# A four-block graph network on one core: the degree products go four at a time behind five edge tiles, the self bias products behind tiles 15 to 19

**Trace summary.** One profiled execution on the slowest core, in us unless ns is written; L12 is line 12 of the kernel. 1 busy time (PEld: TensorE's weight loads), 2 busy tenths in 40 slices (PEclk: granted clock), 3 DMA queues, 4 the chain that ended last, 5 costly groups with the idle time before them and its releaser, 6 DMA issues.

```text
span 901.9 us, 13364 instructions
## 1 busy us (share of the span) xinstructions
PE 801.3 (89%) x3565; PEld 597.4 (66%) x3565; DVE 705.4 (78%) x1261; ACT 540.8 (60%) x1024; POOL 278.0 (31%) x230
## 2 busy tenths in 40 slices
PE   2979888899879899978998989989999889999895
PEld 2657455377557668755776867677677766769674
DVE  7999744789975878896798778977789777898635
ACT  3268311556654332645797677876788776875646
POOL 3000377677000000036560067500774018520000
PEclk9889899989979999997999999999999999999998
DMA  5323266587253440418983199831997249851101
GB/s 118 99 87 93 71 195 195 169 263 235 101 168 155 128 127 1 138 54 174 194 199 102 59 215 214 205 105 51 224 215 183 82 114 204 203 129 47 47 3 56
DMA packets 61335, 122.22 MB, mean 136 GB/s; under 512 B 9096, under 2 KB 22698, under 8 KB 61269
## 3 DMA queue, kind: packets, MB, share of 16 engines
q0 software_dynamic: 22096, 52.18, 26.5%
q1 hardware_dynamic: 39173, 69.17, 25.1%
HBM read 105.60 MB, written 15.73 MB: 135 GB/s over the span
## 4 chain that ended last, share of the span: by engine, by line
PE 67%; DVE 18%; ACT 10%; issue 3%; DMA 2%; ACTq 0%; SPq 0%; DVEq 0%
PE ps L1050 16%; PE ps L1027 11%; PE ps L706 10%; PE ps L1089 6%; PE ps L1074 5%; PE ps L806 4%; PE ps L909 3%; PE ps L963 2%; DVE gathered_parts L1704 2%; PE ps L840 2%; PE ps L698 2%; ACT slot_recs L1151 2%; ACT queued L1303 2%; DVE w L1467 2%; DVE st L1746 1%
## 5 line engine op out<-in xcount | busy, mean ns | idle before, releaser
L678 POOL DMA_INDIRECT queued<-node_rows,srci x92 | 146.2, 1589 | 210.8 <-DMA node_rows<-work 154.7
L1050 PE MATMUL ps<-z_parts,onehot_dst 128*125 128x512 f32 x664 | 192.5, 402 | 3.3 <-DVE z_parts L1956 1.5
L1956 DVE SCALAR_TENSOR_TENSOR z_parts<-ps,z_parts 128x512 fp32r<-128x512 f32 x216 | 146.5, 688 | 40.8 <-ACT z_parts L1359 35.6
L706 PE MATMUL ps<-w,xT 128*125 128x512 f32 x660 | 169.1, 409 | 6.0 <-DVE w L1467 4.9
L1359 ACT ACTIVATE z_parts<-ps 128x512 fp32r<-128x512 f32 x216 | 127.8, 598 | 58.5 <-PE ps L1027 53.6
L706 PEld LDWEIGHTS ps<-w,xT 128*125 128x125 f32 x660 | 125.2, 193 | 37.3 <-issue 7.9
L1050 PEld LDWEIGHTS ps<-z_parts,onehot_dst 128*125 128x125 f32 x664 | 117.9, 186 | 47.3 <-issue 20.1
L1027 PE MATMUL ps<-x_parts,gather_lhs 128*128 x408 | 132.5, 406 | 6.7 <-DVE z_parts L1956 5.2
L1027 PEld LDWEIGHTS ps<-x_parts,gather_lhs 128*128 128x128 f32 x408 | 75.7, 190 | 33.3 <-issue 17.0
L1956 DVE SCALAR_TENSOR_TENSOR z_parts<-queued,z_parts 128x512 fp32r<-128x512 f32 x116 | 79.5, 685 | 8.3 <-ACT z_parts L1359 8.2
L672 POOL DMA_INDIRECT gathered<-rel_rows,rowi x75 | 76.3, 1017 | 28.5 <-issue 19.8
(11 more groups left out here) (285 smaller groups left out, 1138.8 us busy)
## 6 DMA issues: line engine op xcount, KB each, us to landing
w_stage<-in_weights SPq DMA_DIRECT2D x88, 256.0 KB, 3.7
onehot_dst<-onehot_rows SPq DMA_DIRECT2D x80, 250.0 KB, 4.9
onehot_rows<-onehot_dst SPq DMA_DIRECT2D x20, 250.0 KB, 2.3
gather_lhs<-edge_src_rows SPq DMA_DIRECT2D x8, 432.0 KB, 8.4
node_rows<-work SPq DMA_DIRECT2D x20, 160.0 KB, 2.0
queued<-node_rows,srci POOLq DMA_INDIRECT x116, 6.5
node_rows<-work SPq DMA_DIRECT2D x20, 90.0 KB, 2.0
rel_rows<-rel_rows_out SPq DMA_DIRECT2D x10, 160.0 KB, 2.0
```

Source lines behind the costliest of these rows:

```text
L678: gp.indirect_dma_start(Q[k % QR][:, :], None, xb_d, row, compute_op=ALU.add)\
L706: mm = pe.matmul(ps[0:R, bank, :], lt[:, a, k, n * R:(n + 1) * R], w[:, b, k, :], start=first and k == 0 and (a, b) == THREE[0], stop=last ...
L1050: mm = pe.matmul(ps[0:R, d, :], S[:, j // SK % SR, j % SK, :], Z[:, g % ZR, a, :], start=False, stop=False, skip_group_check=True)
L1956: v.scalar_tensor_tensor(out=Z[:, g % ZR, LO, :], in0=of, scalar=0.0, in1=Z[:, g % ZR, HI, :].bitcast(F32), op0=ALU.max, op1=ALU.subtract) ...
```

**Timings so far.**

- median of 3 runs: 906.85 us (906.23 to 907.76)
- the profiled execution: 903.61 us, span 901.9 us
- granted TensorE clock, mean: 0.963
- busy: PE, DVE, ACT, POOL: 801.3, 705.4, 540.8, 278.0 us
- loop over the edge tiles of the first block: about 156.8 to 248.6 us of the span

**Task.**

```python
def block_0(x, W_rel, b_rel, W_self, b_self, src, dst, edge_type, node_type):
    xr = einsum('nd,rde->rne', x, W_rel)                    # three relations
    msg = xr[edge_type, src] + b_rel[edge_type]
    agg = segment_sum(msg, dst, num_segments=625)
    xs = einsum('nd,tde->tne', x, W_self)                   # three node types
    h_self = xs[node_type, arange(625)] + b_self[node_type]
    return relu(h_self + agg)
x = layernorm(x + block_0(...))
cnt = segment_sum(ones, dst)                                # in-degree
x = layernorm(x + block_1(x, cnt, ...))                     # 3 layers, agg / max(cnt, 1)
x = layernorm(x + block_2(x, edge_weight, ...))             # 4 layers
x = layernorm(x + block_3(x, cnt, ...))
```

**Patch.** The degree products come four at a time behind tiles 4 to 8, and all that uses them comes four tiles later in the loop. The two self bias products of each node tile come behind tiles 15 to 19, and after the loop a product of zeros on 16 columns closes each bank. The self products of the second and third node type start one tile later and end one tile earlier.

```diff
--- before.py
+++ after.py
@@ -94,8 +94,9 @@
 DEG_AT = 4
 W4_AT, W5_AT, W6_AT, W7_AT = 10, 24, 50, 72
 FIRST_FILL, FILL_STEP = 20, 3
-FILL_AT = [-1] * NT + [21 + j * 48 // 9 for j in range((NREL - 1) * NT)]
+FILL_AT = [-1] * NT + [22 + j * 46 // 9 for j in range((NREL - 1) * NT)]
 FBANK = (7, 5, 6)
+BIAS_AT = 15
 
 
 class Chain:
@@ -845,13 +846,20 @@
                 mm = close(b)
             mm.then_inc(c_done, 1)
 
-            def deg_rows():
-                pe.wait_ge(c_out2, 3)
+            def deg_rows(s):
+                if s == 0:
+                    pe.wait_ge(c_out2, 3)
                 for h in range(2):
-                    for s in range(NT):
-                        mm = pe.matmul(ps[0:DP, 5 + h, 0:313 - h], onef[0:R, 0:DP], TC[0:R, s, 313 * h:313 + 312 * h],
-                                       start=s == 0, stop=s == NT - 1)
-                mm.then_inc(deg_done, 1)
+                    mm = pe.matmul(ps[0:DP, 5 + h, 0:313 - h], onef[0:R, 0:DP], TC[0:R, s, 313 * h:313 + 312 * h],
+                                   start=s == 0, stop=s == NT - 1)
+                if s == NT - 1:
+                    mm.then_inc(deg_done, 1)
+
+            def self_bias(n):
+                pe.wait_ge(small_in, 64)
+                for a in (HI, LO):
+                    pe.matmul(ps[0:R, n, :], TYP[:, n * R:(n + 1) * R], BSELF[:, a, :], start=False, stop=False,
+                              skip_group_check=True)
 
             def deg_columns():
                 pe.wait_ge(dg_made, 1)
@@ -909,20 +917,18 @@
                     mm = pe.matmul(ps[0:R, d, :], S[:, i // SK % SR, i % SK, :], M[:, i % MR, a, :],
                                    start=False, stop=False, skip_group_check=True)
                 mm.then_inc(m_free, 1)
-                if i == DEG_AT:
-                    deg_rows()
-                if i == DEG_AT + 5:
+                if DEG_AT <= i < DEG_AT + NT:
+                    deg_rows(i - DEG_AT)
+                if i == DEG_AT + 9:
                     deg_columns()
+                if BIAS_AT <= i < BIAS_AT + NT:
+                    self_bias(i - BIAS_AT)
                 while done < NREL * NT * KT and FILL_AT[done // KT] - (KT - 1 - done % KT) * 5 // KT <= i:
                     fill(done)
                     done += 1
             assert done == NREL * NT * KT
-            pe.wait_ge(small_in, 64)
             for n in range(NT):
-                for a in (HI, LO):
-                    mm = pe.matmul(ps[0:R, n, :], TYP[:, n * R:(n + 1) * R], BSELF[:, a, :],
-                                   start=False, stop=a == LO)
-                mm.then_inc(agg_done, 1)
+                close(n, R).then_inc(agg_done, 1)
             def x_tile(l, n):
                 pe.wait_ge(xd_made, NT * l + n + 1)
                 transposes(n, H[0:R, n, :])
@@ -1201,7 +1207,7 @@
             for t in range(TE):
                 if t >= AHEAD:
                     m_high(t)
-                if t == DEG_AT + 7:
+                if t == DEG_AT + 11:
                     act.wait_ge(dg_made, 1)
                     nc.scalar.copy(DGR[:, :], DG[:, :]).then_inc(dgr_made, 1)
                 if t == W4_AT:
@@ -1728,15 +1734,15 @@
                     w_low(6, (t - W6_AT - 4) // 2)
                 if t in range(W7_AT + 4, W7_AT + 12, 2):
                     w_low(7, (t - W7_AT - 4) // 2)
-                if t == DEG_AT + 5:
+                if t == DEG_AT + 9:
                     v.wait_ge(deg_done, 1)
                     v.tensor_scalar(DG[:, 0:313], ps[0:DP, 5, 0:313], 1.0, None, ALU.max)
                     v.tensor_scalar(DG[:, 313:N], ps[0:DP, 6, 0:312], 1.0, None, ALU.max).then_inc(dg_made, 1)
-                if t == DEG_AT + 9:
+                if t == DEG_AT + 13:
                     v.wait_ge(dgr_made, 1)
                     v.tensor_tensor(DGR[32:DP, :], DG[32:DP, :], DGR[32:DP, :].bitcast(F32), ALU.subtract)\
                         .then_inc(dgr_made, 1)
-                if t == DEG_AT + 11:
+                if t == DEG_AT + 15:
                     degrees()
             for i in range(NREL * NT):
                 if FILL_AT[i] + MR + 1 >= TE:
```

**Forecast.** In the edge tile loop VectorE was taken to set the pace from 172 to 178 us, TensorE from about 181 us. Gains of 1.2 + 0.5 + 0.7 = 2.4 us gave 904.5 us, 8 times in 10 between 901.6 and 907.2.

**After the run.** About level: a run takes 0.31% more time than it did.

The change makes the kernel slower: 907.29 us, the median of 34 runs, against 904.17 us for 34 runs of the kernel before beside them. The ratio is 1.0031, 95% interval 1.0018 to 1.0044, so about 2.8 us are lost. The forecast started from 906.85 us, the median of the first three of the 34 runs before; that start lies 2.7 us above the median of all. The runs of one kernel range over some 8 to 11 us (901.16 to 909.49 us before, 901.38 to 912.48 us after), so a single execution says little about the total; the traces are read by stretch.

What follows compares the result with a forecast made beforehand.

Steps and rivals of the forecast that it cites:

- Spreading the degree products gains 1.2 us: Edge tile loop, before the self products: VectorE works on during the degree products instead of running dry, 1.2 us gained.
- The self bias fits into TensorE's idle time: Between tiles 15 and 19: the self bias's 2.74 us fits TensorE's idle 2.83 of 6 us, nearly free.
- A busier TensorE keeps its clock, worth 0.7 us: After the half idle stage: busier TensorE may shorten the low clock; 0.7 us counted, a fifth of 3.4 us.
- A shorter end of the loop gains 0.5 us: End of the edge tile loop: VectorE starts behind one short product rather than two, 0.5 us gained.
- The way to a slower kernel that the prediction named: Among the self products: clock falls later, 3.4 us paid again, gains of 1.7 stay, 908.6 us; slower by over 0.2%: 0.12.

**Why the prediction was wrong.**

The prediction was 904.5 us, a gain of 2.4 us on 906.85; measured was a loss of 0.31%, 2.8 us. The main cause is the self bias products behind tiles 15 to 19. With them alone the kernel took 910.11 us against 903.36 us (ratio 1.0058, 1.0036 to 1.0081); with the rest of the change alone it took 900.55 us against 903.36 us (ratio 0.9967, 0.9945 to 0.9988). They have only 3 rows, they occupy TensorE, and the clock stays at half while they run: 13.6 us at half clock after the change, 6.8 us before. That is 6.8 us more at half speed, worth 3.4 us of TensorE's work, in a stretch where TensorE had become the bound. The granted clocks of all executions say the same: over the whole program the median is 78 us at half clock after the change and 70 us before.

**Spreading the degree products gains 1.2 us: right in sign, too small in size.** Alone they brought 3.0 us by the ratio, and 2.9 us of it lie in the loop, which took 85.9 us rather than 88.8 from the first degree product to the first addition behind it. The 1.2 us were counted for the time ahead of the self products, and there they were found: with the degree products alone tile 16 starts 16.3 us behind tile 4 rather than 17.5 (16.1 with the full change), because VectorE works on while the degree products run. This is net of a cost that the prediction put at nothing: from tile 4 to tile 9, with the same products in smaller groups, the loop takes 9.14 us (160.33 to 169.47) where it took 8.54 us (159.93 to 168.47). The rest wasn't foreseen. With the degree products alone the clock came back 1.9 us into the self products rather than 5.4 us into them; by an estimate from these figures that is worth 1.8 us. Whether the spreading brings this about, or only the moment at which the clock falls, isn't shown.

**The self bias fits into TensorE's idle time: this step failed.** The idle 2.83 of 6 us were read from the stage 172 to 178 us at full clock. Only the first pair of bias products ran at that clock (0.72 us by its row); the other four pairs came from 177.58 us on, and the stage from 178 us already showed a clock of 0.59 and TensorE 5.37 of 6.00 us busy in the kernel before. There tile and bias took 1.14 and 1.15 us, 2.29 us together, where the loop before had needed some 1.5 us a tile at VectorE's pace (two tiles from 174.44 to 177.43 us), and VectorE was left waiting (busy 1.98 of 6 us from 184 to 190 us). What looked like idle time was idle only at full clock.

**A busier TensorE keeps its clock, worth 0.7 us: this step failed too, and in sign.** TensorE was busier, 4.93 of 6 us rather than 3.17 from 172 to 178 us and 6.00 of 6 us from 178 to 184 us, and the clock was at half for longer. What was missing is the number of rows. With 30 more products of 3 rows at these places TensorE was busy for 26 us without a gap, over 21 of them mostly with products of 3 rows, and the clock stood at 0.50 all that time (919.92 us, ratio 1.0153); with the same 30 products on 128 rows the stretch at half clock was 3.4 us rather than 27.3 (907.11 us, ratio 1.0038). And with two products of 128 rows in the place of each pair of bias products the clock never fell in this stage, and the kernel took 899.79 us against 903.19 us (ratio 0.9965): the same slots, the same number of products, and a gain in the place of a loss. So the reasoning "a busier TensorE holds the clock" held here for products of 128 rows and not for products of 3.

The Trainium skill, TensorE: Matmul & The Clock Gate, Part 1 (What's actually happening), says that a hardware monitor sets the clock by how busy the engine has been recently. By that rule over 21 busy us, mostly with 3 rows, would have brought the clock back; they did not, and with 128 rows in the same products it came back, so the measurement decides: busy time with few rows did not count here as busy time with full rows did. The same page of the Trainium skill, under Why this matters for your kernels, says that a product on 32 rows takes as long as one on 128; the rows here agree for 3 and 128, with 0.72 us for two bias products and 0.62 to 0.73 us for two of 128 rows at full clock. By the time to the next start they differ, though: between two tiles a pair of 3 rows took 0.65 us (208.20 to 208.86 us with the bias behind tiles 40 to 44) and a pair of 128 rows 0.47 us (176.05 to 176.52 us).

**A shorter end of the loop gains 0.5 us: right.** The first addition came 0.14 us behind the last tile rather than 0.76 us, 0.6 us gained. But this is all that there was to gain by moving the bias, since VectorE sets the pace behind the loop: the second addition follows the first by 2.28 us before and after. Moved to tiles 40 to 44, at full clock, the bias cost 0.84 us a tile, 4.2 us in all, and the kernel took 903.73 us against 903.19 us (ratio 1.0013, 0.9988 to 1.0037).

**The way to a slower kernel that the prediction named** was a clock that falls later and costs another 3.4 us. The size is what was found and the clock is the cause, but it didn't fall later: it fell 3 us earlier (in the step from 176 us rather than from 178 us) and stayed down twice as long. That the size agrees is luck. The earlier fall isn't the work of the bias products either: with the self bias alone the clock fell at about 174.4 us, ahead of the first of them at 174.71 us. What goes with them is the late return.

What stays open: how many rows a product needs to count for the clock (only 3 and 128 were run); what sets the moment of the fall; and how the loss divides between the time of the bias products themselves and the slower tiles and self products around them, since no run had the bias products at tiles 15 to 19 at full clock.

**What to carry to other kernels.**

Before work is moved into idle time of TensorE, look at the granted clock of that very stage: at half clock the idle time shrinks and the moved work costs about double (1.15 us rather than 0.65 us for a pair of bias products, from start to start). Work with few rows took TensorE's time like any other here but didn't hold its clock, so it is best left where another engine sets the pace, as here behind the loop, where ten such products cost 0.6 us. Splitting one long piece of TensorE work into small ones behind several tiles paid here (ratio 0.9967), where the long piece had starved VectorE through a ring of four buffers. Judge two moves made together one by one: here one gained 3 us and the other lost over 5.

**What the hardware showed that was not expected.**

- Over 21 us of TensorE without a gap, four fifths of the products on 3 rows, at 0.50 of the clock (1.2 rather than 2.4 GHz) all the time; with 128 rows in the added products, 3.4 us at half clock. Over all executions the medians for the whole program are 91 and 67 us at half clock.
- Ten added products of 128 rows that nothing needs cost no time that could be measured (ratio 0.9965 with them, 0.9967 without), and in their profile the fall to half clock near 180 us, 6.8 us long in the kernel before, was gone. Over all executions the whole program has a median of 59 us at half clock with them and 66 us without.
- A pair of bias products between tile and self products costs 0.84 us at full clock, though from its start to the next start it takes 0.65 us (202.18 to 202.83 us). The rest shows in its neighbours: the three self products behind it took 0.79 us to the next start (202.83 to 203.62 us) rather than 0.69 (217.80 to 218.49 us), and the tile 0.56 us rather than 0.47.
